# Second attention of a two-layer transformer step: row maxima by pairs of 64-row matmuls, one PSUM ring of six banks

## The chip, the cores and the metric

The kernel runs on one core of one Trainium2 chip. The metric is device time in microseconds (us) of one execution, less is better. The engines are TensorE (PE, with PEld for its weight loads), VectorE (DVE), ScalarE (ACT), GpSimd (POOL) and SyncE (SP, which issues most DMAs).

## What is computed

The reference is two layers on x[16, 512, 128]: each layer normalises, then adds an attention and a mixture of experts. The change lies in the attention of the second layer:

```python
b, n, _ = x.shape                      # 16, 512, 128; 16 heads of 8, 4 key heads
x_norm = _rms_norm(x, g)
q = (x_norm @ w_q).reshape(b, n, 16, 8).transpose(0, 2, 1, 3) * rf
k = (x_norm @ w_k).reshape(b, n, 4, 8).transpose(0, 2, 1, 3) * rf
v = (x_norm @ w_v).reshape(b, n, 4, 8).transpose(0, 2, 1, 3)
q5 = q.reshape(b, 4, 4, n, 8)          # query head = 4 * group + key head
qkt = jnp.einsum('brkqa,bkca->brkqc', q5, k) / sqrt(128)
attn = jax.nn.softmax(qkt, axis=-1)
s = jnp.einsum('brkqc,bkca->brkqa', attn, v)   # then s + s @ w_o
```

## The kernel before

The program has four parts, one after the other: first attention with routing, first experts, second attention with routing (`layer1_attention`), second experts. Inside a part the order of each engine's work is written out by hand, and engines wait for each other by counting semaphores.

Second attention treats one batch of 512 tokens at a time. q and k are split in three bf16 parts each; the nine products of parts are stacked along the contraction, 9 x 8 = 72 rows (`SROW`), in `qst` (queries) and `kex` (keys). Two more rows hold the negated row maximum in two bf16 parts against rows of ones (`KROWS` = 74). The stacks are filled by SyncE's DMAs from DRAM copies of the parts (`k_stack`, `q_stack`), the maximum's rows by `shift`.

A batch has 16 steps s. Group g = s // 4 is four query heads, kt = s % 4 a tile of 128 keys. In step s PE makes four score matmuls (`scores`, 128 keys x 512 queries, 74 rows, into `ps_e`), ACT takes their exponentials into `pt` (`exps`), and PE multiplies the exponentials of the step before with v (`values`, four heads side by side, fp32, into `ps_v`). A softmax needs each query's maximum first, so eight steps ahead (`AHEAD`) PE makes the same product the other way round (`score_max`, 128 queries x 512 keys, 72 rows, into `ps_mx`), and DVE reduces it to one number a query (`row_max`, into `mx`). After a group's 16 reductions `max_columns` transposes `mx`, DVE's `shifts` makes the two bf16 rows, and SyncE's `shift` puts them into `qst`.

`ps_mx` and `ps_e` are rings of three PSUM banks each:

```python
pe.wait_ge(exp_done, 64 * b + n + 3 - ring_back(p, n))   # L1757, before a score
pe.wait_ge(mx_done, 64 * b + n + 3 - ring_back(p, n))    # L1785, before a maximum
```

Between these, at fixed steps, PE does the work of other batches into one more bank `ps_j`: `x_rows` (s = 7, transposes), `project` (7 and 9), `k_columns`, `q_columns`, `token_rows`, `s_rows`, `s_project` (3), `ranks` (15), `max_columns`. DVE has `slots` (end of step 15), `choose` (0), `choose_index` (2), `statistics` (end of 2), `one_hot` (3), `moments`, `output` (4), `normalise`, `keep_x1`. `statistics` waits for GpSimd's `combine` of the batch two ahead (`comb_done`), which waits for rows gathered by GpSimd's indirect DMAs; these are released by counts of `pv`, the finished `values`.

Of the kernel before, what the change touches and what calls it, by code (L numbers as in the profile page):

```python
# [1110 lines left out]


def layer1_attention(nc, k, ys_d, base_d, meta_d, rf_d, rows2_d, qparts_d, kparts_d, we1_d):
# [6 lines left out]
    with ExitStack() as ctx:  # L1120
# [46 lines left out]
        ps_mx = ps("c_ps_mx", [P, RING, L])  # L1167
        ps_e = ps("c_ps_e", [P, RING, L])
# [21 lines left out]
        with nc.Block() as block:  # L1190

            @block.sync
            def _(sp):
# [17 lines left out]
                def k_stack(i, o):  # L1211

                    b, h, p = batch(i, o)
                    if not (isinstance(b, int) and b < 2):
                        sp.wait_ge(s_ps, 64 * (b - 1))
                        sp.wait_ge(mx_ps, 64 * (b - 1))
                    sp.wait_ge(k_out[p], 16 * (h + 1))
                    for a in range(3):
                        sp.dma_start(kex[PART * a:PART * (a + 1), p].rearrange("r c l -> r (c l)"),
                                     kparts_d[p].rearrange("j (d c) l -> d j (c l)", d=DH1)).then_inc(k_in[p], 16)  # L1220

                def q_stack(i, o):
# [3 lines left out]
                    for a in range(3):  # L1226
                        sp.dma_start(qst[PART * a:PART * (a + 1), p].rearrange("r c l -> r (c l)"),
                                     qparts_d[p, a].rearrange("(d c) l -> d (c l)", d=DH1).unsqueeze(1)
                                     .to_broadcast([DH1, 3, H1 * L])).then_inc(q_in[p], 16)

                def first_q_stack():

                    sp.wait_ge(q_out[0], 16)
                    for half, landed in ((0, q_half), (1, q_in[0])):
                        heads = slice(half * H1 // 2, (half + 1) * H1 // 2)
                        cols = slice(half * H1 * L // 2, (half + 1) * H1 * L // 2)
                        for a in range(3):
                            sp.dma_start(qst[PART * a:PART * (a + 1), 0, heads].rearrange("r c l -> r (c l)"),
                                         qparts_d[0, a].rearrange("(d c) l -> d (c l)", d=DH1)[:, cols].unsqueeze(1)
                                         .to_broadcast([DH1, 3, H1 * L // 2])).then_inc(landed, 16)  # L1240
# [46 lines left out]
            def _(pool):  # L1287
# [153 lines left out]
                pool.wait_ge(const_in, 32)  # L1441
# [589 lines left out]
```

## Time and profile before

| | us |
|---|---|
| median of 3 runs | 1664.69 (1663.28 to 1666.56) |
| profiled execution | 1668.29 |
| its span, first to last instruction | 1666.3 |
| PE busy | 1501.2 |
| DVE busy | 1174.1 |
| ACT busy | 941.1 |
| POOL busy | 844.8 |

A row of a timeline has start, duration, engine, line, operation, output<-inputs, count; one line's instructions that follow each other are merged, and [idle before <-releaser] says how long the engine had stood still and what ended it. A matmul's duration reaches beyond the start of the next one, so times between matmuls are read from start to start. fp32 matmuls have two records each, except transposes.

### The profile page before, as it was taken

To read this page: it belongs to the slowest core of one execution; us is meant where nothing else is said; L and a number is where in the kernel's file an instruction comes from. 1 tells how busy PE (TensorE), PEld (TensorE's weight loads), DVE (VectorE), ACT (ScalarE), POOL (GpSimd) and SP (SyncE) were. 2 spreads that over 40 slices of the span, in tenths; PEclk is the share of its full clock that TensorE was granted. 3 is DMA by queue.
4 is the path that set the end of the run, shared out by engine and by line. 5 is a ranking of instruction groups with operands and counts; after the bars stand their busy time and mean duration, and the time that the engine had idled before them with its cause. 6 is when DMAs were issued, how large, how long until landed. Compare 5 with 4: busy or idle time off the path is not lost. (4 is left out here: it accounts for less than half of the span.)

```text
span 1666.3 us, 29781 instructions
## 1 busy us (share of the span) xinstructions
PE 1501.2 (90%) x9488; PEld 778.2 (47%) x9488; DVE 1174.1 (70%) x3105; ACT 941.1 (56%) x1805; POOL 844.8 (51%) x989
## 2 busy tenths in 40 slices
PE   3999989969994389999999999999999999839996
PEld 1444444449994123333333333333333333239996
DVE  3677777753333568889888888989889999514443
ACT  2565555534442147777777777777777777712221
POOL 4788888834002563556555655556555621014443
PEclk9999999989997569999999999999999999969998
DMA  1111111179996221122112221122212210347771
GB/s 38 49 55 52 52 58 52 54 206 302 302 301 186 64 61 40 54 77 70 57 45 72 76 65 50 56 76 62 61 50 72 69 52 14 107 142 237 241 239 61
DMA packets 141520, 165.75 MB, mean 99 GB/s; under 512 B 28011, under 2 KB 114155, under 8 KB 140139
## 3 DMA queue, kind: packets, MB, share of 16 engines
q1 hardware_dynamic: 88932, 74.76, 15.6%
q10 hardware_dynamic: 38608, 58.62, 11.6%
q0 software_dynamic: 13824, 30.47, 6.0%
q8 instruction: 78, 1.28, 0.3%
q14 instruction: 78, 0.63, 0.1%
HBM read 111.93 MB, written 51.30 MB: 98 GB/s over the span
## 5 line engine op out<-in xcount | busy, mean ns | idle before, releaser
L1554 DVE TENSOR_REDUCE c_mx<-c_ps_mx 128x1 f32<-128x512 f32 x1024 | 648.4, 682 | 88.5 <-PE c_ps_mx L1786 85.2
L1460 ACT ACTIVATE c_pt<-c_ps_e 128x512 f32<-128x512 f32 x1024 | 555.4, 603 | 202.2 <-PE c_ps_e L1758 197.6
L1786 PE MATMUL c_ps_mx<-c_kex,c_qst 72*128 72x512 bf16 x1024 | 399.9, 393 | 19.9 <-DVE c_mx L1554 11.8
L1758 PE MATMUL c_ps_e<-c_qst,c_kex 74*128 74x512 bf16 x1024 | 390.4, 384 | 1.7 <-ACT c_pt L1460 1.6
L1771 PE MATMUL c_ps_v<-c_pt,c_vp 128*32 128x512 f32 x2048 | 275.3, 610 | 1.1 <-ACT c_pt L1460 0.7
L1297 POOL DMA_INDIRECT c_gy<-ys,mt x128 | 124.1, 969 | 280.5 <-PE c_ps_v L1771 133.5
L1786 PEld LDWEIGHTS c_ps_mx<-c_kex,c_qst 72*128 72x128 bf16 x1024 | 101.0, 99 | 335.0 <-DVE c_mx L1554 233.7
L1000 PE MATMUL f_ps_h<-f_xT,f_w 128*128 128x256 f32 x800 | 196.3, 385 | 0.2 <-DVE f_xT L1066 0.2
L560 ACT ACTIVATE a_pt<-a_ps_s,temp 128x1024 f32<-128x1024 f32 (+3 forms) x128 | 113.0, 884 | 94.4 <-PE a_ps_s L654 87.9
L502 POOL DMA_INDIRECT xs<-a_xn,a_meta x128 | 134.7, 1053 | 35.1 <-issue 32.6
L1000 PEld LDWEIGHTS f_ps_h<-f_xT,f_w 128*128 128x128 f32 x800 | 145.1, 194 | 15.9 <-issue 0.6
L1010 PEld LDWEIGHTS f_ps_y<-f_w,f_h 128*128 128x128 f32 x1120 | 143.6, 192 | 6.0
L1010 PE MATMUL f_ps_y<-f_w,f_h 128*128 128x128 f32 x1120 | 144.0, 275 | 0.0
L1390 POOL DMA_INDIRECT rows<-c_row,c_bsl x64 | 63.8, 998 | 155.5 <-PE c_ps_v L1771 124.2
L953 POOL DMA_INDIRECT out<-f_y,f_x x80 | 76.5, 956 | 117.1 <-DVE f_y L1084 104.6
L1758 PEld LDWEIGHTS c_ps_e<-c_qst,c_kex 74*128 74x128 bf16 x1024 | 100.5, 98 | 72.6 <-ACT c_pt L1460 16.7
L1031 ACT ACTIVATE f_h<-f_ps_h,f_w 128x256 f32<-128x256 f32 x160 | 68.3, 473 | 89.5 <-PE f_ps_h L1000 88.6
L1027 ACT ACTIVATE f_g<-f_ps_h 128x256 f32<-128x256 f32 x120 | 46.0, 383 | 123.5 <-PE f_ps_h L1000 104.3
L651 PE MATMUL a_ps_s<-a_qT,a_kT 32*128 32x128 f32 (+3 forms) x512 | 108.4, 501 | 0.3
L1088 DVE TENSOR_TENSOR f_y<-f_ps_y,f_w 128x256 f32<-128x256 f32 x80 | 33.9, 423 | 97.2 <-PE f_ps_y L1010 97.2
L1076 DVE TENSOR_TENSOR f_h<-f_ps_h,f_g 128x256 f32<-128x256 f32 x120 | 50.9, 424 | 67.1 <-ACT f_g L1027 67.1
L1771 PEld LDWEIGHTS c_ps_v<-c_pt,c_vp 128*32 128x32 f32 x2048 | 40.5, 108 | 109.8 <-ACT c_pt L1460 57.2
(225 smaller groups left out, 1905.3 us busy)
## 6 DMA issues: line engine op xcount, KB each, us to landing
f_w<-in_we ACTq DMA_DIRECT2D x80, 321.0 KB, 4.5
f_w<-in_we ACTq DMA_DIRECT2D x37, 576.0 KB, 4.8
c_qst<-qparts SPq DMA_DIRECT2D x45, 384.0 KB
f_x<-rows SPq DMA_DIRECT2D x40, 257.0 KB, 3.9
f_x<-xs SPq DMA_DIRECT2D x80, 128.0 KB, 4.5
ys<-f_y ACTq DMA_DIRECT2D x80, 128.0 KB, 4.4
qparts<-c_qp SPq DMA_DIRECT2D x16, 384.0 KB, 2.5
c_kex<-kparts SPq DMA_DIRECT2D x48, 96.0 KB
```

The costliest lines, as they stand in the source:

```text
L502: nc.gpsimd.indirect_dma_start(xs_d, bass.IndirectOffsetOnAxis(ap=meta[:, b % 2, c * NT + t:c * NT + t + 1], axis=0), xn[:, b % RX, t, :], ...
L560: nc.scalar.activation(pt[:, kt % 2, 2 * pr:2 * pr + 2, 0:n], ps_s[:, u % 2, :, 0:n], ACT.Exp, bias=k.temp[:, 3:4], scale=k.temp[:, 1:2]). ...
L651: nc.tensor.matmul(ps_s[:, u % 2, j, 0:L - kt * P], kT[r, b % 2, kt * P:(kt + 1) * P], qT[r, b % 2, kt * P:L], start=True, stop=False)
L953: nc.gpsimd.indirect_dma_start(ys_d, bass.IndirectOffsetOnAxis(ap=x[:, q, t, 2 * D:ROW].bitcast(U32), axis=0), y[:, q, t, :], None).then_i ...
L1000: last = nc.tensor.matmul(ps_h[u][:, n, :], w[q][:, col:col + P], xT[:, q % 2, :], start=True, stop=True)
L1010: last = nc.tensor.matmul(ps_y[q % 2][:, t * D:(t + 1) * D], h[:, q % 2, c, t * P:(t + 1) * P], w[q][:, col:col + D], start=c == 0, stop=c ...
L1297: nc.gpsimd.indirect_dma_start(gy[:, p, n, :], None, ys_d, bass.IndirectOffsetOnAxis(ap=mt[:, p, n:n + 1], axis=0)).then_inc(gathered[p], 16)
L1460: nc.scalar.activation(pt[:, s % 4, hl, :], ps_e[:, ring_bank(p, n)], ACT.Exp, scale=QSCALE).then_inc(exp_done, 1)
L1554: nc.vector.tensor_reduce(mx[:, g % 2, n % 16:n % 16 + 1], ps_mx[:, ring_bank(p, n)], AX, ALU.max).then_inc(mx_done, 1)
L1758: nc.tensor.matmul(ps_e[:, ring_bank(p, n)], kex[:, p, hl, kt * P:(kt + 1) * P], qst[:, p, HL * g + hl, :], start=True, stop=True).then_in ...
L1771: last = nc.tensor.matmul(ps_v[32 * hl:32 * (hl + 1), :], vp[:, p, kt, hl, :], pt[:, s % 4, hl, :], start=kt == 0, stop=kt == NT - 1)
L1786: nc.tensor.matmul(ps_mx[:, ring_bank(p, n)], qst[0:SROW, p, HL * g + hl, qt * P:(qt + 1) * P], kex[0:SROW, p, hl, :], start=True, stop=Tr ...
```

## The change

- A row maximum's matmul has 64 rows instead of 72: eight of the nine products of parts. Key heads 0 and 2 stand at partitions 0 to 63, heads 1 and 3 at 64 to 127. `score_max` now makes a pair of matmuls, one for each half of the partitions, into two neighbouring banks, and `row_max` reduces both in one instruction, two numbers a query. There are 512 pairs and 512 reductions where there were 1024 of each.
- The scores of the lower heads read rows 0 to 73 as before, those of the upper heads all 128: their ninth product and the maximum's rows lie at 0 to 9, and 10 to 63 are zeros, set once by DVE.
- `ps_e` and `ps_mx` are one tile `c_ps_s` of six banks: pair m in `m_bank(m)`, score n in `e_bank(n)`. A score now waits for `mx_done`, a pair for `exp_done`.
- Heads are reordered in the columns of the stacks; the stacks and the shift rows are filled by more and smaller DMAs (7 for 3, 4 for 2).
- PE's order in a step: pair, two scores, values, pair, two scores, other work.

```diff
+def e_bank(n):
+    return (4 * (n // 2) + 2 + n % 2) % 6
+def m_bank(m):
+    return 4 * (m - 2 * AHEAD) % 6
...
-        ps_mx = ps("c_ps_mx", [P, RING, L])
-        ps_e = ps("c_ps_e", [P, RING, L])
+        ps_e = ps_mx = ps("c_ps_s", [P, 6, L])
...
-                    for a in range(3):
-                        sp.dma_start(kex[PART * a:PART * (a + 1), p].rearrange("r c l -> r (c l)"),
-                                     kparts_d[p].rearrange("j (d c) l -> d j (c l)", d=DH1)).then_inc(k_in[p], 16)
+                    for par in range(2):
+                        base, cols = P // 2 * par, slice(par * KV1 // 2, (par + 1) * KV1 // 2)
+                        parts = kparts_d[p].rearrange("j (d c) l -> d j c l", d=DH1)[:, :, cols, :].rearrange("d j c l -> d j (c l)")
+                        for a in range(2):
+                            sp.dma_start(kex[base + PART * a:base + PART * (a + 1), p, cols].rearrange("r c l -> r (c l)"),
+                                         parts).then_inc(k_in[p], 16)
...
-                    nc.vector.tensor_reduce(mx[:, g % 2, n % 16:n % 16 + 1], ps_mx[:, ring_bank(p, n)], AX, ALU.max).then_inc(mx_done, 1)
+                    dve.wait_ge(mx_ps, 32 * b + m + 1)
+                    bank = m_bank(32 * b + m)
+                    nc.vector.tensor_reduce(mx[:, g % 2, 0:NT * HL].rearrange("p (a c) -> p a c", a=2)[:, :, m % 8],
+                                            ps_mx[:, bank:bank + 2, :], AX, ALU.max).then_inc(mx_done, 1)
...
                 nc.vector.memset(ones2[:], 1.0).then_inc(made, 1)
+                nc.vector.memset(kex[0:P // 2, :, KV1 // 2:KV1, :], 0.0).then_inc(made, 1)
+                nc.vector.memset(qst[0:P // 2, :, H1 // 2:H1, :], 0.0).then_inc(made, 1)
...
-                    pe.wait_ge(exp_done, 64 * b + n + 3 - ring_back(p, n))
-                    nc.tensor.matmul(ps_e[:, ring_bank(p, n)], kex[:, p, hl, kt * P:(kt + 1) * P],
-                                     qst[:, p, HL * g + hl, :], start=True, stop=True).then_inc(s_ps, 1)
+                    half = 32 * b + n // 2
+                    if half + 2 * AHEAD - 1 < 32 * NB:
+                        pe.wait_ge(mx_done, half + 2 * AHEAD + 2)
+                    else:
+                        pe.wait_ge(exp_done, 64 * b + n - 6 + 3)
+                    rows = SCORE_ROWS[hl % 2]
+                    nc.tensor.matmul(ps_e[:, e_bank(64 * b + n)], kex[rows, p, k_head(hl), kt * P:(kt + 1) * P],
+                                     qst[rows, p, q_head(g, hl), :], start=True, stop=True).then_inc(s_ps, 1)
...
+                    pair = 32 * b + m
+                    if pair >= 2 * AHEAD + 2:
+                        pe.wait_ge(exp_done, 2 * (pair - 2 * AHEAD - 1) + 2)
+                    else:
+                        pe.wait_ge(mx_done, max(pair, 2))
+                    for par in range(2):
+                        rows, hl = MAX_ROWS[par], 2 * (m // 4 % 2) + par
+                        last = nc.tensor.matmul(ps_mx[:, m_bank(32 * b + m) + par], qst[rows, p, q_head(g, hl), qt * P:(qt + 1) * P],
+                                                kex[rows, p, k_head(hl), :], start=True, stop=True)
+                    last.then_inc(mx_ps, 1)
...
                     for s in range(16):
+                        maximum(i, o, s, 0)
                         scores(i, o, s, 0)
-                        maximum(i, o, s, 0)
                         if s == 7 and nxt2:
                             free = x_rows(free, i, o + 2)
                         scores(i, o, s, 1)
-                        maximum(i, o, s, 1)
-                        scores(i, o, s, 2)
                         if s > 0:
                             values(i, o, s - 1)
                         elif prev:
                             values(i, o - 1, 15)
-                        maximum(i, o, s, 2)
+                        maximum(i, o, s, 1)
+                        scores(i, o, s, 2)
                         scores(i, o, s, 3)
-                        maximum(i, o, s, 3)
```

In `mx_done` and `exp_done` two counts are given at the start. So score n of half step h = n // 2 waits until the reduction of pair h + 15 is done, and pair h + 16 waits until the exponentials of half step h - 2 are.

**The order on PE.** Step 10 of the first batch, before. L1758 is a score, L1786 a maximum, L1771 the values, L1797 the transposes of another piece of work:

```order
L1758 MATMUL c_ps_e<-c_qst,c_kex 128x512 [waits c_exp]
L1786 MATMUL c_ps_mx<-c_kex,c_qst 128x512 [waits c_mx_done]
L1758 MATMUL c_ps_e<-c_qst,c_kex 128x512 [waits c_exp]
L1786 MATMUL c_ps_mx<-c_kex,c_qst 128x512 [waits c_mx_done]
L1758 MATMUL c_ps_e<-c_qst,c_kex 128x512 [waits c_exp]
L1771 MATMUL c_ps_v<-c_pt,c_vp 32x512 [waits c_exp]
L1771 MATMUL c_ps_v<-c_pt,c_vp 32x512 x3
L1786 MATMUL c_ps_mx<-c_kex,c_qst 128x512 [waits c_mx_done]
L1758 MATMUL c_ps_e<-c_qst,c_kex 128x512 [waits c_exp]
L1786 MATMUL c_ps_mx<-c_kex,c_qst 128x512 [waits c_mx_done]
L1797 MATMUL c_ps_j<-ident,c_ov 128x128 [waits c_ov_sb,c_prj_sb]
L1797 MATMUL c_ps_j<-ident,c_ov 128x128 x3
```

The same step after the change (L1835 is a maximum, L1801 a score, L1814 the values, L1847 the transposes):

```order
L1835 MATMUL c_ps_s<-c_kex,c_qst 128x512 [waits c_exp]
L1835 MATMUL c_ps_s<-c_kex,c_qst 128x512
L1801 MATMUL c_ps_s<-c_qst,c_kex 128x512 [waits c_mx_done] x2
L1814 MATMUL c_ps_v<-c_pt,c_vp 32x512 [waits c_exp]
L1814 MATMUL c_ps_v<-c_pt,c_vp 32x512 x3
L1835 MATMUL c_ps_s<-c_kex,c_qst 128x512 [waits c_exp]
L1835 MATMUL c_ps_s<-c_kex,c_qst 128x512
L1801 MATMUL c_ps_s<-c_qst,c_kex 128x512 [waits c_mx_done] x2
L1847 MATMUL c_ps_j<-ident,c_ov 128x128 [waits c_ov_sb,c_prj_sb]
L1847 MATMUL c_ps_j<-ident,c_ov 128x128 x3
L1835 MATMUL c_ps_s<-c_kex,c_qst 128x512 [waits c_exp]
```

Scores and maxima alternated; now two maxima stand together, then two scores, and the values stand between the step's first scores and its second pair. The maxima of a pair have one wait, now for the exponentials, and the scores wait for the reductions.

**The order on DVE.** Steps 1 to 3 of the first batch, before. L1554 is a reduction, L1611 `choose_index`, L1644 `statistics`:

```order
L1554 TENSOR_REDUCE c_mx<-c_ps_mx 128x1 [waits c_mx_ps] x4
L1611 MAX_INDEX c_ix<-c_mx,c_prj 128x8 x4
L1554 TENSOR_REDUCE c_mx<-c_ps_mx 128x1 [waits c_mx_ps,a_pool_fac]
L1554 TENSOR_REDUCE c_mx<-c_ps_mx 128x1 [waits c_mx_ps]
L1644 BN_STATS c_stats<-c_x 128x6 [waits c_rstd_r,c_comb]
L1644 BN_STATS c_stats<-c_x 128x6 x3
L1554 TENSOR_REDUCE c_mx<-c_ps_mx 128x1 [waits c_mx_ps,a_pool_ln]
L1554 TENSOR_REDUCE c_mx<-c_ps_mx 128x1 [waits c_mx_ps]
```

And after (L1591 is a reduction of two banks, L1649 `choose_index`, L1682 `statistics`, L1654 the start of `one_hot`):

```order
L1591 TENSOR_REDUCE c_mx<-c_ps_s 128x2 [waits c_mx_ps] x2
L1649 MAX_INDEX c_ix<-c_mx,c_prj 128x8 x4
L1591 TENSOR_REDUCE c_mx<-c_ps_s 128x2 [waits c_mx_ps,a_pool_fac]
L1682 BN_STATS c_stats<-c_x 128x6 [waits c_rstd_r,c_comb]
L1682 BN_STATS c_stats<-c_x 128x6 x3
L1591 TENSOR_REDUCE c_mx<-c_ps_s 128x2 [waits c_mx_ps,a_pool_ln]
L1654 CAST c_ixf<-c_ix 128x4
```

Where two reductions stood there is now one; the other work keeps its places between them.

**The order in SyncE's queue.** The start of a batch, before. L1219 fills the key stack, L1246 the maximum's rows, L1227 the query stack:

```order
L1219 DMA c_kex<-kparts 24x1x2048 [waits c_k_out1,c_mx_ps,c_s_ps]
L1219 DMA c_kex<-kparts 24x1x2048 x2
L1246 DMA c_qst<-c_shb 1x16x128 [waits c_sh_r]
L1246 DMA c_qst<-c_shb 1x16x128
L1227 DMA c_qst<-qparts 24x1x8192 [waits c_q_out1]
L1227 DMA c_qst<-qparts 24x1x8192 x2
L1246 DMA c_qst<-c_shb 1x16x128 [waits c_sh_r]
L1246 DMA c_qst<-c_shb 1x16x128
```

And after (L1235, L1239 and L1241 fill the key stack, L1279 the maximum's rows):

```order
L1235 DMA c_kex<-kparts 24x1x1024 [waits c_k_out1,c_mx_ps,c_s_ps]
L1235 DMA c_kex<-kparts 24x1x1024
L1239 DMA c_kex<-kparts 24x1024
L1235 DMA c_kex<-kparts 24x1x1024 x2
L1239 DMA c_kex<-kparts 16x1024
L1241 DMA c_kex<-kparts 8x1024
L1279 DMA c_qst<-c_shb 1x8x128 [waits c_sh_r]
L1279 DMA c_qst<-c_shb 1x8x128 x3
```

The maximum's rows stand behind seven DMAs of the key stack instead of three, and are four instead of two themselves.

## Rows read from the trace of the kernel before

**Rows 1.** The page, sections 1 and 2.

```profile
PE 1501.2 (90%) x9488; PEld 778.2 (47%) x9488; DVE 1174.1 (70%) x3105; ACT 941.1 (56%) x1805; POOL 844.8 (51%) x989
...
PEclk9999999989997569999999999999999999969998
```

**Rows 2.** Stretches of second attention; per engine busy us (instructions), then clock, DMA.

```profile
597.40:659.15 61.75, 58.07 (x293) 19.66 (x292) 46.02 (x101) 41.97 (x79) 33.06 (x39) 0.85 0.18 50
659.15:1356.04 696.89, 687.84 (x4114) 260.79 (x4111) 622.02 (x1470) 525.77 (x1015) 390.21 (x451) 1.00 0.22 63
1356.04:1431.30 75.26, 74.98 (x453) 26.93 (x449) 69.64 (x156) 54.55 (x104) 7.52 (x10) 1.00 0.11 33
1431.30:1452.84 21.54, 19.20 (x115) 4.99 (x112) 7.95 (x31) 18.31 (x36) 1.70 (x2) 1.00 0.55 177
```

**Rows 3.** PE in order of time (merged), one step: start, us, count.

```profile
903.35 0.38 PE L1758 MATMUL c_ps_e<-c_qst,c_kex 74*128 74x512 bf16 x1
903.66 1.07 PE L1771 MATMUL c_ps_v<-c_pt,c_vp 128*32 128x512 f32 x8
904.66 0.39 PE L1786 MATMUL c_ps_mx<-c_kex,c_qst 72*128 72x512 bf16 x1
904.88 0.38 PE L1758 MATMUL c_ps_e<-c_qst,c_kex 74*128 74x512 bf16 x1
```

**Rows 4.** All engines around 905 us: the reduction of the matmul at 904.66.

```profile
905.09 0.69 DVE L1554 TENSOR_REDUCE c_mx<-c_ps_mx 128x1 f32<-128x512 f32 x1 [0.62 <-PE c_ps_mx L1786]
```

**Rows 5.** PE, first attention: two 32-row matmuls, then a 128-row one.

```profile
300.97 0.49 PE L651 MATMUL a_ps_s<-a_qT,a_kT 32*128 32x384 f32 x2
301.39 0.23 PE L654 MATMUL a_ps_s<-causal,ident_b 128*128 128x128 bf16 x1
```

**Rows 6.** All engines, 574 us: a weight load released by a reduction.

```profile
573.37 0.69 DVE L1554 TENSOR_REDUCE c_mx<-c_ps_mx 128x1 f32<-128x512 f32 x1 [5.70 <-PE c_ps_mx L1786]
...
574.11 0.10 PEld L1786 LDWEIGHTS c_ps_mx<-c_kex,c_qst 72*128 72x128 bf16 x1 [0.83 <-DVE c_mx L1554]
```

**Rows 7.** DVE in order of time, 928 to 946 us.

```profile
928.87 0.18 DVE L1625 TENSOR_TENSOR c_pos<-c_ps_j,run 128x32 f32<-128x32 f32 x1
...
929.81 1.29 DVE L1554 TENSOR_REDUCE c_mx<-c_ps_mx 128x1 f32<-128x512 f32 x2
931.02 0.36 DVE L1605 MAX8 c_mx<-c_prj 128x8 f32<-128x8 f32 x4
931.42 2.48 DVE L1554 TENSOR_REDUCE c_mx<-c_ps_mx 128x1 f32<-128x512 f32 x4
...
940.15 0.87 DVE L1644 BATCH_NORM_STATS2 c_stats<-c_x 128x6 f32<-128x128 f32 x4 [0.99 <-POOL c_x L1312]
...
942.26 0.16 DVE L1616 CAST c_ixf<-c_ix 128x4 f32<-128x4 uint32 x1
...
942.77 1.28 DVE L1554 TENSOR_REDUCE c_mx<-c_ps_mx 128x1 f32<-128x512 f32 x2
```

**Rows 8.** PE: the other matmuls within a step.

```profile
630.00 0.60 PE L1797 MATMUL c_ps_j<-ident,c_xn 128*128 128x128 f32 x4
...
639.33 0.84 PE L1812 MATMUL c_ps_j<-w,c_xnT 128*128 128x200 f32 x4
...
942.03 1.06 PE L1872 MATMUL c_ps_j<-wo,c_sT 128*128 128x128 f32 x8
```

**Rows 9.** Line 1644, 659 to 1356 us: idle before it, by releaser.

```profile
  POOL c_x L1312: 6.3, 8
```

**Rows 10.** PE, last steps of second attention.

```profile
1441.85 0.39 PE L1758 MATMUL c_ps_e<-c_qst,c_kex 74*128 74x512 bf16 x1 [0.26 <-ACT c_pt L1460]
```

**Rows 11.** SyncE queue, DMA issues in batch 0.

```profile
609.17 2.14 SPq L1219 DMA_DIRECT2D c_kex<-kparts  x3
```

**Rows 12.** DVE at the start of second attention.

```profile
525.93 3.47 DVE L1693 MEMSET c_ones<- 2x4096 bf16 x1 [5.75 <-PEq L72]
...
537.15 1.23 DVE L1702 TENSOR_TENSOR c_gy<-c_gy,mt 128x1024 f32<-128x1024 f32 x1 [7.45 <-issue]
```

More of the change, by code:

```diff
@@ L1142, in layer1_attention @@
         kp = sb("c_kp", [32, 3, L], BF16)
-        qst = sb("c_qst", [KROWS, 2, H1, L], BF16)
-        kex = sb("c_kex", [KROWS, 2, KV1, L], BF16)
-        ones2 = sb("c_ones2", [2, 2 * KV1 * L], BF16)
+        qst = sb("c_qst", [P, 2, H1, L], BF16)
+        kex = sb("c_kex", [P, 2, KV1, L], BF16)
+        ones2 = sb("c_ones2", [2, KV1 * L], BF16)
         mx = sb("c_mx", [P, 2, P])
@@ L1225, in q_stack @@
                     sp.wait_ge(q_out[p], 16 * (h + 1))
[L1226 to L1229, printed above, removed]
+                    q_columns(p, 0, H1 // 2, q_in[p])
                 def first_q_stack():
                     sp.wait_ge(q_out[0], 16)
[L1234 to L1240, printed above, removed]
+                    q_columns(0, 0, H1 // 4, q_half)
+                    q_columns(0, H1 // 4, H1 // 2, q_in[0])
                 def shift(i, o, g):
@@ L1244, in shift @@
                     sp.wait_ge(sh_ready, 4 * b + g + 1)
-                    for n in range(2):
-                        sp.dma_start(qst[SROW + n:SROW + n + 1, p, HL * g:HL * (g + 1), :],
-                                     shb[:, g % 2, n, :]).then_inc(sh_in[g % 2], 16)
+                    for par in range(2):
+                        first = q_head(g, par)
+                        for n in range(2):
+                            row = SHIFT_ROW[par] + n
+                            sp.dma_start(qst[row:row + 1, p, first:first + 2, :],
+                                         shb[8 * par:8 * par + 8, g % 2, n, :]).then_inc(sh_in[g % 2], 16)
                 def body(i, o):
@@ L1266, in _ @@
                 sp.dma_start(rf[:], rf_d.rearrange("(t p) d -> p t d", p=P)).then_inc(const_in, 16)
-                sp.wait_ge(made, 1)
-                sp.dma_start(kex[SROW:SROW + 2], ones2[:]).then_inc(const_in, 16)
+                sp.wait_ge(made, 3)
+                for par in range(2):
+                    row = SHIFT_ROW[par]
+                    sp.dma_start(kex[row:row + 2, :, par * KV1 // 2:(par + 1) * KV1 // 2, :].rearrange("r p c l -> r p (c l)"),
+                                 ones2[:].rearrange("r (p m) -> r p m", p=2)).then_inc(const_in, 16)
                 load(0, 2)
@@ L1440, in _ @@
                 normal_rows(0, 1)
[L1441 removed]
+                pool.wait_ge(const_in, 48)
                 rotate(0, 1)
@@ L1739, in _ @@
                 for m in range(AHEAD):
-                    for j in range(4):
-                        row_max(0, 0, 4 * m + j)
+                    for j in range(2):
+                        row_max(0, 0, 2 * m + j)
                     if m == 3:
@@ L1925, in _ @@
                 for m in range(AHEAD):
-                    for j in range(4):
-                        score_max(0, 0, 4 * m + j)
+                    for j in range(2):
+                        score_max(0, 0, 2 * m + j)
                     if m == 2:
@@ L1985, in laid_out, with heads_last @@
 def laid_out(a):
-    def heads_last(w, heads):
-        return w.reshape(D, heads, DH1).transpose(0, 2, 1).reshape(D, heads * DH1)
+    def heads_last(w, order):
+        return w.reshape(D, len(order), DH1)[:, order].transpose(0, 2, 1).reshape(D, len(order) * DH1)
+    q_order = sorted(range(H1), key=lambda c: q_head(c // KV1, c % KV1))
+    k_order = sorted(range(KV1), key=k_head)
     def chunked(w):
```

80 lines of the change are left out of this document (48 added, 32 removed).

## The prediction

> **What bounds the kernel now.** I read the page first: TensorE (PE) is busy 90% of the span, VectorE (DVE) 70%, ScalarE (ACT) 56% [rows 1]. The change touches only the second attention, so I cut that out of the trace, with a batch counted from its first score matmul. The 13 middle batches take 696.89 us, 53.61 each, and PE is busy in 687.84 of them, DVE in 622.02; the granted clock is 1.00 [rows 2]. I call E a score matmul (L1758), M a maximum matmul (L1786), V the eight value records of a step, R a reduction (L1554). A step of before is E M E M E V M E M. M to the next E is 904.88 − 904.66 = 0.22 us, E to V is 903.66 − 903.35 = 0.31, V to M is 1.00 [rows 3]. So seven gaps of 0.22, one of 0.31 and one of 1.00 make 2.85 us, 45.6 for 16 steps. The rest of a batch is the other matmuls, issued one after another: two of 0.60, 0.84 and 1.06 are shown, of which the last 0.16 to 0.17 of each is its final matmul's tail and overlaps the next one [rows 8]. PE is the bound: it hardly stops, and what DVE makes it wait is small because both rings let it run on.
>
> **The change on PE.** An M of 72 rows becomes half of a pair of 64-row matmuls. The nearest row is the first attention's pair of 32-row matmuls: both lie in 0.49 us, where one alone would last almost as long, so such a pair runs at the same time; its successor of 128 rows starts 0.42 after it, where 2 x 384 columns at 2.4 GHz need 0.32 [rows 5]. So leaving a row-tiled pair costs some 0.09 us beyond the streaming, the same as going from E into V (0.31 against 0.22) [rows 3, 5]. I charge a pair 0.01 to its second half and 0.31 to the next E, and 0.31 from an E to a pair. The new step is pair, E, E, V, pair, E, E: 0.32 + 0.22 + 0.31 + 1.00 + 0.32 + 0.22 + 0.31 = 2.70. PE's own work falls by 0.15 a step only, not by the 0.44 of two matmuls. The Trainium skill, TensorEngine Tiling (Array Packing), puts "Up to 2×" on a contraction of 64 rows or fewer (Theoretical Speedup), and says that changing the tiling mode drains the engine (Key Properties). By the first alone a step would save 0.44, by both about what the rows give.
>
> **The change on the waits.** This decides it. All tiles now share one ring of six banks in the order pair, E, E, pair, E, E. Counting the waits in the diff: the first E of a half step needs the R of the half step before it (the bank of that pair), and a pair needs the exponentials of two half steps before. Call the two reductions of a step Ra and Rb. Then Rb of one step releases E0 of the next; E0, E1, V and the second pair follow it in program order on PE; and that pair feeds the next Rb. Nothing in this loop can be done ahead. Its length:
>
> - end of R to the matmul that it releases: 574.11 − (573.37 + 0.69) = 0.05 [rows 6]
> - E0 to E1 0.22, E1 to V 0.31, V to the pair 1.00 [rows 3], second half of the pair 0.01
> - M to the start of its R: 905.09 − 904.66 = 0.43 [rows 3, 4]
> - the R over two banks. No such R is in the trace. Above: twice the pitch of four reductions, 2 x (2.48 − 0.68)/3 = 1.20, plus the 0.09 by which the last overlaps, 1.29 [rows 7]; below: the 1.20. A DVE pass over 1024 elements took 1.23 [rows 12]; I take that.
>
> The sum is 3.25 us a step, 52.0 a batch. The DVE has only 2 x 1.14 = 2.28 of reductions in it, PE 2.70, so both now wait for each other. Before, three banks of M let PE be up to three matmuls ahead; now E queues behind R.
>
> What comes on top, since each step is the longer of the loop and its rival:
>
> - the four transposes of line 1797 between E0 and E1 in step 7: 0.60 − 0.16 = +0.44 [rows 8]
> - work between the last E of a step and the next pair is hidden up to a point. From the second pair PE needs 0.01 + 0.31 + 0.22 + 0.22 + x + 0.09 + 0.01 + 0.31 to E0, against 0.01 + 0.43 + 1.23 + 0.05 = 1.72 through R: x may be 0.55. Line 1812 (0.84 − 0.17 = 0.67) exceeds it by 0.12, twice; line 1872 (0.89) by 0.34; the transposes by nothing [rows 8]
> - DVE between Rb and the next Rb has 3.25 − 2.28 = 0.97 for other work. From step 15 to 0: L1625 to L1633, 929.81 − 928.87 = 0.94, and L1605, 0.40: +0.37. From step 2 to 3: L1644 0.87, L1616 to L1620 942.77 − 942.26 = 0.51: +0.41 [rows 7]. L1644 also waits for GpSimd's combination (0.99 us in this batch), 6.3 us over the 13 batches, 0.48 each [rows 7, 9]. The gathers in front of it are released by values the same number of steps earlier, and steps hardly change, so I keep it: +0.48
>
> A batch: 52.0 + 0.44 + 0.24 + 0.34 + 0.37 + 0.41 + 0.48 = 54.28, against 53.61: +0.67, for 13 batches **+8.7**.
>
> Batch 14 and the first eight steps of batch 15 took 75.26 [rows 2]. They lack most of the extra PE work, so PE was faster there (3.14 a step), but the loop is not: 24 x 3.25 + 0.37 + 2 x 0.34 = 79.05, **+3.8**. The last eight steps have no M. There E waited for ACT because it had three banks (0.26 in a row [rows 10]); with six it doesn't. PE then needs 3 x 0.22 + 0.31 + 1.00 = 1.97 a step, 15.8, plus some 2 of other work, of 21.54: **−3**.
>
> Batch 0 took 61.75 at a clock of 0.85 [rows 2]. Of its slow steps PE is the bound at 1.2 GHz, and some four of them gain twice 0.15: −1.2. The ordinary +0.67 stays. SyncE now issues seven DMAs in place of three for each stack, at 0.71 each [rows 11], and the shift rows of group 1 stand behind the k stack: 4 x 0.71 = 2.8 later, and here, unlike in later batches, the E that needs them comes within a few us. Together **+2.4**.
>
> The fill before batch 0: eight more issues stand ahead of the first pair, 5.7 us. The first R stood at 573.37 and the first E at 597.40, 24.0 later [rows 2, 6]; 16 reductions at 1.14 are 18.2 instead. 5.7 + 18.2 = 23.9: nothing. The memsets of c_kex and c_qst add 10240 − 2048 bf16 columns net to the 4096 of c_ones in 3.47 us: 6.9 more, 525.93 + 3.47 + 6.9 = 536.3, under the wait for gathered rows that ends at 537.15 [rows 12]: nothing, with 0.5 us in hand after two small memsets; should the new ones be slower by a tenth, a microsecond shows. Eight more shift DMAs and eight more stack DMAs a batch are 11 us of SyncE issue in 54; in a full batch they end steps before their use.
>
> Sum: 8.7 + 3.8 − 3 + 2.4 = +11.9. The profiled execution took 1668.29, its span 1666.3 and 2.0 around it, so 1680.2 in its terms; the median is 1664.69, 3.6 less: **1676.6**, say 1677. A measurement of this kernel tells about 0.2% (3.3 us) from no change.
>
> **The rivals.**
>
> - *PE's stream decides* (faster). If some link of the loop isn't there, say that the pairs' reductions run far enough ahead, 0.15 x 248 steps = 37 us are saved, and 3 at the end: about 1625. For it: PE busy 98.7% of the middle batches [rows 2]. Against it: the six banks are counted, and no order of the code breaks the loop. The skill's "Up to 2×" (same page) speaks for this side. 13%.
> - *The loop is 0.05 shorter* than its links read singly (R nearer 1.20, waits overlapping): 248 x 0.05 = 12 back, 1665, no change; from 0.07 less it is faster. 13%.
> - *The pair runs one after the other*: bf16 pairs of 64 rows are not in the trace. The loop gains 0.21: +52, 1729. Against it [rows 5]. 5%.
> - *The clock falls*. PE would be busy about 92% where it was 98.7. The page's slices at 8 and 9 tenths busy in the first attention show 9 for the clock [rows 1], and batch 0 paid 8.1 us for 0.85 [rows 2], 0.54 for each 0.01. At a mean of 0.98 it would be +1.1 a batch, 1693. 7%.
> - *As forecast*, 1667 to 1690: 62%.
>
> **How the numbers follow.** The forecast's own range is ±0.04 us on a loop of 248 rounds (±10), and ±3 for the start and end. The range 1653 to 1702 takes in the shorter loop and the clock, and leaves out the serial pair and PE's stream. Faster by over 0.2%: 13% and a third of the shorter loop, 17%. Within 0.2%: 10%. Slower: 73%.
>
> **What would show it.** In the profile after: two line-1835 matmuls starting 0.01 apart, and 0.31 to the next E (else the serial pair). A steady period of 3.2 to 3.3 us a step, with V starting at a fixed time after each Rb. R of two banks at 1.20 to 1.29. PE idle before L1801, released by DVE, some 0.4 us in most steps; DVE idle before L1591, released by PE, in most steps: both wait. If PE shows no idle time before L1801, the stream decides and I am wrong; if DVE shows none, R is longer than I think.

## The result, and the profile after

| | us | against before, same chip |
|---|---|---|
| median of 8 runs, before | 1665.99 (1663.28 to 1669.95) | |
| median of 8 runs, after | 1692.85 (1691.31 to 1695.01) | ratio 1.0161, 95% interval 1.0149 to 1.0173 |
| span of the profiled execution, after | 1691.1 | +24.8 |

The kernel became slower by 1.6%, 27 us, where the forecast had 12. The direction, the loop that slows it and the range held; the size did not, and the last eight steps moved the other way. The page of the changed kernel, its lines on PE and on the granted clock, and three of its costliest groups (count | busy us, mean ns | idle us before it, most of it ended by):

```profile
PE 1461.9 (86%) x9488; PEld 721.9 (43%) x9488; DVE 1147.2 (68%) x2595; ACT 936.3 (55%) x1805; POOL 846.3 (50%) x989
...
PEclk9999999989996589999999999999999999969998
...
L1591 DVE TENSOR_REDUCE c_mx<-c_ps_s 128x2 f32<-128x1024 f32 x512 | 617.7, 1222 | 142.7 <-PE c_ps_s L1835 138.1
...
L1801 PE MATMUL c_ps_s<-c_qst,c_kex 74*128 74x512 bf16 (+1 forms) x1024 | 314.2, 387 | 56.2 <-DVE c_mx L1591 48.2
L1814 PE MATMUL c_ps_v<-c_pt,c_vp 128*32 128x512 f32 x2048 | 274.5, 607 | 14.8 <-ACT c_ov L1502 7.4
```

PE has 39.3 us less work than in [rows 1] and the kernel is longer all the same. PE now stands still before the scores (L1801), until the reduction (L1591) is done, and DVE stands still before the reduction, 142.7 us, until the maxima (L1835) are. The clock differs in two slices at the start of second attention alone (there 7 and 6 tenths before, 6 and 8 now).

The same four stretches as in [rows 2], divided at the same events: first score of batch 0, of batch 1 and of batch 14, 0.15 us after the start of the last maximum, start of the last copy out of `ps_v`. Columns as in [rows 2].

```profile
597.40:661.11 63.71, 53.16 (x292) 14.86 (x293) 44.43 (x72) 41.01 (x79) 35.38 (x41) 0.89 0.17 50
661.11:1374.66 713.55, 665.13 (x4109) 218.30 (x4109) 599.39 (x1054) 520.84 (x1015) 390.11 (x450) 1.00 0.20 61
1374.66:1453.81 79.15, 72.26 (x442) 21.13 (x442) 65.94 (x105) 54.29 (x103) 7.32 (x9) 1.00 0.10 30
1453.81:1478.78 24.97, 19.25 (x117) 5.08 (x115) 8.03 (x30) 18.70 (x36) 1.92 (x2) 1.00 0.50 163
```

| stretch | before | after | difference | forecast |
|---|---|---|---|---|
| up to the first score | 597.40 | 597.40 | 0 | 0 |
| batch 0 | 61.75 | 63.71 | +2.0 | +2.4 |
| 13 middle batches | 696.89 | 713.55 | +16.7 | +8.7 |
| batch 14 and half of 15 | 75.26 | 79.15 | +3.9 | +3.8 |
| last eight steps | 21.54 | 24.97 | +3.4 | −3 |
| the rest | 213.5 | 212.3 | −1.1 | 0 |

The last two stretches meet behind the last maximum, and that no longer stands at the same place in its step: the first score of the last eight steps comes 0.07 after that point before, and 1.65 after it now. Before:

```profile
1431.37 1.02 PE L1758 MATMUL c_ps_e<-c_qst,c_kex 74*128 74x512 bf16 x3
```

After:

```profile
1455.46 0.59 PE L1801 MATMUL c_ps_s<-c_qst,c_kex 74*128 74x512 bf16 x2 [0.87 <-DVE c_mx L1591]
```

With that score as the border, batch 14 and half of 15 became longer by 5.5 us (75.33 to 80.80) and the last eight steps by 1.9 (21.47 to 23.32).

In the middle stretch PE is busy 665.13 of 713.55 us, 93%, where it was 98.7%, and the first score stands at 597.40 in both. Two rows of the table are off, the middle batches by 8.0 and the last eight steps by 6.4 (with that score as the border 4.9, and batch 14 and half of 15 by 1.7). With the rest's −1.1 and the small differences of the other rows they make the 12.9 us between the forecast's span difference and the measured one.

**The loop.** PE in order of time, from the values that step 10 issues to those of step 11, where nothing disturbs it (start, us, operation, count):

```profile
916.03 1.06 PE L1814 MATMUL c_ps_v<-c_pt,c_vp 128*32 128x512 f32 x8
917.03 0.39 PE L1835 MATMUL c_ps_s<-c_kex,c_qst 64*128 64x512 bf16 x2
917.35 0.61 PE L1801 MATMUL c_ps_s<-c_qst,c_kex 74*128 74x512 bf16 x2
917.80 0.60 PE L1847 MATMUL c_ps_j<-ident,c_ov 128*128 128x128 f32 x4
918.33 0.39 PE L1835 MATMUL c_ps_s<-c_kex,c_qst 64*128 64x512 bf16 x2
918.75 0.61 PE L1801 MATMUL c_ps_s<-c_qst,c_kex 74*128 74x512 bf16 x2
919.28 1.06 PE L1814 MATMUL c_ps_v<-c_pt,c_vp 128*32 128x512 f32 x8
```

DVE in the same step:

```profile
917.46 1.23 DVE L1591 TENSOR_REDUCE c_mx<-c_ps_s 128x2 f32<-128x1024 f32 x1 [0.63 <-PE c_ps_s L1835]
```

Values (L1814) start at 916.03; the second pair 1.00 later; its reduction 0.43 after that, lasting 1.23; the first score 0.06 after its end (918.75 − 918.69); the next values 0.53 after the score. From one start of the values to the next is 919.28 − 916.03 = 3.25 us, the forecast's loop to the hundredth. The two scores and the transposes between (917.35 to 918.33) cost nothing here.

**The waits** of the 13 middle batches (us in total, times, longest):

```profile
DVE c_mx L1591 <- PE c_ps_s L1835: 103.1, 181, 1.3
...
PE c_ps_s L1801 <- DVE c_mx L1591: 33.2, 94, 0.8
...
PE c_ps_v L1814 <- ACT c_ov L1502: 5.0, 13, 0.4
...
DVE c_stats L1682 <- POOL c_x L1348: 0.5, 1, 0.5
```

Both engines wait for each other, as the forecast said. PE's wait before the scores shows in 94 of the 208 steps and not in most: where a pair stands directly ahead, its record covers the wait (918.33 + 0.39, with the score at 918.75). Two rows are not as forecast: values wait for an ACT copy (`c_ov`, L1502) once in each batch, and `statistics` (L1682) waits for GpSimd 0.5 us in all, where [rows 9] had 6.3.

**Step 5**, where that copy is met; its values stand at 898.84. PE:

```profile
896.13 0.39 PE L1835 MATMUL c_ps_s<-c_kex,c_qst 64*128 64x512 bf16 x2
896.69 0.61 PE L1801 MATMUL c_ps_s<-c_qst,c_kex 74*128 74x512 bf16 x2 [0.17 <-DVE c_mx L1591]
...
898.84 1.06 PE L1814 MATMUL c_ps_v<-c_pt,c_vp 128*32 128x512 f32 x8 [0.39 <-ACT c_ov L1502]
```

ACT at the same time:

```profile
897.12 1.09 ACT L1496 ACTIVATE c_pt<-c_ps_s 128x512 f32<-128x512 f32 x2 [1.01 <-PE c_ps_s L1801]
898.09 0.60 ACT L1502 ACTIVATE c_ov<-c_ps_v 128x512 f32<-128x512 f32 x1
```

`c_ov` is the copy of a finished group out of `ps_v`; the values of a new group need it. It stands behind all four exponentials of step 4. Score 2 of step 4, the third of its four, starts at 896.69. Its exponential starts 0.43 later, that and the next and the copy end at 898.69, and the values start at 898.84: 2.15 after score 2. In the loop they start 1.93 after it (917.35 to 919.28). So in steps 5, 9 and 13 the way through ACT is longer than the way through DVE by 0.22, and the loop takes that on. Ahead of step 5 score 2 itself came late: 0.56 after its pair (896.13 to 896.69) in place of 0.32, waiting for DVE, and that 0.24 is passed on whole.

### The profile page after: what moved, and what is told of

It is laid out like the page before. It is cut to its first block and busy times, and to the rows that moved or that the text cites. A ratio compares the mean times of both kernels' runs of the same rounds, so it can differ in the third digit from the quotient of the medians.

```text
span 1691.1 us, 29532 instructions
## 1 busy us (share of the span) xinstructions
PE 1461.9 (86%) x9488; PEld 721.9 (43%) x9488; DVE 1147.2 (68%) x2595; ACT 936.3 (55%) x1805; POOL 846.3 (50%) x989
## 5 line engine op out<-in xcount | busy, mean ns | idle before, releaser
L1591 DVE TENSOR_REDUCE c_mx<-c_ps_s 128x2 f32<-128x1024 f32 x512 | 617.7, 1222 | 142.7 <-PE c_ps_s L1835 138.1
L1496 ACT ACTIVATE c_pt<-c_ps_s 128x512 f32<-128x512 f32 x1024 | 558.3, 600 | 245.3 <-PE c_ps_s L1801 245.2
L1801 PE MATMUL c_ps_s<-c_qst,c_kex 74*128 74x512 bf16 (+1 forms) x1024 | 314.2, 387 | 56.2 <-DVE c_mx L1591 48.2
L1814 PE MATMUL c_ps_v<-c_pt,c_vp 128*32 128x512 f32 x2048 | 274.5, 607 | 14.8 <-ACT c_ov L1502 7.4
L1835 PE MATMUL c_ps_s<-c_kex,c_qst 64*128 64x512 bf16 x1024 | 202.2, 394 | 14.5 <-issue 11.4
L1835 PEld LDWEIGHTS c_ps_s<-c_kex,c_qst 64*128 64x128 bf16 x1024 | 49.0, 93 | 282.7 <-ACT c_pt L1496 186.5
L1801 PEld LDWEIGHTS c_ps_s<-c_qst,c_kex 74*128 74x128 bf16 (+1 forms) x1024 | 60.5, 97 | 193.4 <-DVE c_mx L1591 127.2
L1814 PEld LDWEIGHTS c_ps_v<-c_pt,c_vp 128*32 128x32 f32 x2048 | 42.1, 108 | 125.5 <-ACT c_pt L1496 87.4
```

The source lines that it names most:

```text
L1496: nc.scalar.activation(pt[:, s % 4, hl, :], ps_e[:, e_bank(64 * b + n)], ACT.Exp, scale=QSCALE).then_inc(exp_done, 1)
L1591: nc.vector.tensor_reduce(mx[:, g % 2, 0:NT * HL].rearrange("p (a c) -> p a c", a=2)[:, :, m % 8], ps_mx[:, bank:bank + 2, :], AX, ALU.max ...
L1801: nc.tensor.matmul(ps_e[:, e_bank(64 * b + n)], kex[rows, p, k_head(hl), kt * P:(kt + 1) * P], qst[rows, p, q_head(g, hl), :], start=True, ...
L1814: last = nc.tensor.matmul(ps_v[32 * hl:32 * (hl + 1), :], vp[:, p, kt, hl, :], pt[:, s % 4, hl, :], start=kt == 0, stop=kt == NT - 1)
L1835: last = nc.tensor.matmul(ps_mx[:, m_bank(32 * b + m) + par], qst[rows, p, q_head(g, hl), qt * P:(qt + 1) * P], kex[rows, p, k_head(hl), : ...
```

## Experiments

The kernels below are the changed kernel with one edit each, the last two with two and three. A batch's length is the distance from its first exponential to that of the next, a mean over the 13 middle batches; it is 53.61 before and 54.89 after. "Tail" is the time from the start of the last reduction to the start of the last exponential, 19.3 before and 22.9 after.

| kernel | median us | ratio to before (95%) | batch | tail |
|---|---|---|---|---|
| after | 1692.85 | 1.0161 (1.0149 to 1.0173) | 54.89 | 22.9 |
| values behind the pair | 1660.55 | 0.996 (0.9942 to 0.9978) | 52.93 | 23.4 |
| copy after the second exponential | 1680.01 | 1.0078 (1.0057 to 1.0098) | 53.98 | |
| two one-bank reductions | 1708.37 | 1.0244 (1.0223 to 1.0266) | 55.84 | |
| transposes of step 7 moved | 1688.3 | 1.012 (1.0099 to 1.0141) | 54.45 | |
| last steps reordered | 1691.26 | 1.0165 (1.0136 to 1.0193) | 54.89 | 19.9 |
| values behind the pair, last steps reordered | 1654.57 | 0.9947 (0.9935 to 0.996) | 52.83 | 20.1 |
| the same, and the copy earlier | 1652.49 | 0.993 (0.9906 to 0.9954) | 52.74 | 20.3 |

The first five stood beside runs of before with medians of 1666.0 to 1666.5, the last three beside 1663.1; so the ratios compare, the medians of different rows less well.

### Values behind the second pair

The loop holds the eight value matmuls only because they stand between score 1 and the second pair. This takes them out of it and leaves PE's work as it is.

```diff
                         scores(i, o, s, 1)
+                        maximum(i, o, s, 1)
                         if s > 0:
                             values(i, o, s - 1)
                         elif prev:
                             values(i, o - 1, 15)
-                        maximum(i, o, s, 1)
                         scores(i, o, s, 2)
```

> PE's order in a step becomes pair, two scores, pair, values, two scores: only the values and the second pair change places. Theory A (the loop): in the changed kernel each step waits round reduction, two scores, values, second pair, reduction, 3.25 us long. With the values behind the pair the loop is 0.06 + 0.23 + 0.31 + 0.43 + 1.23 = 2.26 us, and PE's stream of 2.70 a step decides, with its other work (some 7 us a batch) now on the path: 50 to 51.5 us a batch in place of 54.9, about 1640 us in all. Theory B (throughput): six shared banks or DVE's amount of work (617.7 us of reductions) limit the steps; neither is changed by this, so it stays at 1685 to 1695. Theory C (ACT): values wait for exponentials and copies; since the values stand later, part of it goes, at most 1680.

Measured: 1660.55 us (1659.54 to 1661.5), a batch 52.93. The kernel gained 32 us of span on the changed one (1691.1 to 1659.1) and is now a little faster than before. So the loop with the values in it was what made the change slow; that the shared banks or DVE's amount of work limit the steps (theory B) falls. The one way through ACT that held the values (theory C) is worth 13 us of the 32, by the next run. The 32 us include it, since values that come late delay no reduction any more. The loop's rest, 0.06 + 0.22 + 0.32 + 0.43 + 1.23 = 2.26, is under PE's own 2.70 a step. But the expected 1640 us and a batch of 50 to 51.5 were not reached. By PE's stream it would be 53.61 − 16 x 0.15 = 51.2. What is left shows in the waits of this kernel from 660 to 1346 us:

```profile
PE c_ps_s L1801 <- DVE c_mx L1591: 20.3, 41, 1.2
...
DVE c_stats L1682 <- POOL c_x L1348: 7.6, 13, 1.0
...
PE c_ps_v L1814 <- ACT c_ov L1502: 2.5, 13, 0.2
```

20.3 us in 41 waits are 1.6 a batch, about what is missing. PE in order of time where one of them stands, step 3:

```profile
881.96 1.07 PE L1814 MATMUL c_ps_v<-c_pt,c_vp 128*32 128x512 f32 x8
883.83 0.61 PE L1801 MATMUL c_ps_s<-c_qst,c_kex 74*128 74x512 bf16 x2 [0.81 <-DVE c_mx L1591]
884.28 1.05 PE L1922 MATMUL c_ps_j<-wo,c_sT 128*128 128x128 f32 x8
```

DVE just ahead of it:

```profile
881.64 0.87 DVE L1682 BATCH_NORM_STATS2 c_stats<-c_x 128x6 f32<-128x128 f32 x4 [0.60 <-POOL c_x L1348]
882.55 1.23 DVE L1591 TENSOR_REDUCE c_mx<-c_ps_s 128x2 f32<-128x1024 f32 x1
```

The scores stand 0.81 behind a reduction that `statistics` made late, and `statistics` itself had waited 0.60 for GpSimd. It does so in all 13 middle batches of this kernel, 7.6 us in all, where the changed kernel had 0.5 and before 6.3. So the wait for DVE at this place is in part a wait for GpSimd's `combine`; no run here took it away.

### The copy after the second exponential

```diff
                         for hl in range(1, HL):
                             exps(i, o, s, hl)
-                        if s == 0 and prev:
-                            ov_copy(i, o - 1, 3)
-                        if s > 0 and s % 4 == 0:
-                            ov_copy(i, o, s // 4 - 1)
+                            if hl == 1 and s == 0 and prev:
+                                ov_copy(i, o - 1, 3)
+                            if hl == 1 and s > 0 and s % 4 == 0:
+                                ov_copy(i, o, s // 4 - 1)
```

> ACT copies the values' bank to SBUF (c_ov) after the second exponential of steps 0, 4, 8, 12 instead of after the fourth. In the trace of the changed kernel the values of steps 1, 5, 9 and 13 start 0.03, 0.46, 0.22 and 0.22 us later after their scores than the others. If it is the copy behind the last exponential that holds them (theory A), this goes: 0.9 us a batch, some 13 us in all, and 2 more in the last steps, where two values wait for c_ov for 1 us each: about 1678. If it is the exponentials themselves (theory B), the copy only delays them, and the time stays within 3 us of 1693.

Measured: 1680.01 (1679.33 to 1681.58), the batch 0.91 shorter. In the changed kernel the values of steps 5, 9 and 13 start 0.45, 0.22 and 0.22 later than 3.25 after the ones before (medians over the middle batches). Here these three are gone and step 1 is 0.02 shorter (0.32 over 3.25 became 0.29), 0.91 in all. PE in order of time in this kernel, four starts of the values, in steps 4 to 7:

```profile
891.21 1.07 PE L1814 MATMUL c_ps_v<-c_pt,c_vp 128*32 128x512 f32 x8
...
894.46 1.07 PE L1814 MATMUL c_ps_v<-c_pt,c_vp 128*32 128x512 f32 x8
...
897.71 1.07 PE L1814 MATMUL c_ps_v<-c_pt,c_vp 128*32 128x512 f32 x8
...
901.40 1.06 PE L1814 MATMUL c_ps_v<-c_pt,c_vp 128*32 128x512 f32 x8
```

894.46 and 897.71 stand 3.25 after the one before, step 5 included; step 7 has its 0.44 of transposes more. In this loop the place of one ACT instruction was worth 13 us, more than the whole forecast of the change for the middle batches.

### Two reductions of one bank each

```diff
-                    nc.vector.tensor_reduce(mx[:, g % 2, 0:NT * HL].rearrange("p (a c) -> p a c", a=2)[:, :, m % 8],
-                                            ps_mx[:, bank:bank + 2, :], AX, ALU.max).then_inc(mx_done, 1)
+                    for par in range(2):
+                        col = NT * HL // 2 * par + m % 8
+                        last = nc.vector.tensor_reduce(mx[:, g % 2, col:col + 1], ps_mx[:, bank + par], AX, ALU.max)
+                    last.then_inc(mx_done, 1)
```

> The reduction over two banks becomes two of one bank each, as before the change; all else as in the changed kernel. Theory A (the loop): the second one ends at 0.60 + 0.69 = 1.29 us after the start in place of 1.23, so each step grows by 0.06, and by 0.11 where DVE decides (three steps a batch): 1.1 us a batch, 16 us in all, about 1709. Theory B (PE's stream decides, and DVE has slack): no change. Theory C (DVE's throughput decides everywhere): 0.11 a step, 1.8 a batch, 28 in all, 1720.

Measured: 1708.37 (1706.53 to 1709.48), the batch 0.95 longer. DVE in order of time, a pair of the split reductions:

```profile
917.05 1.29 DVE L1593 TENSOR_REDUCE c_mx<-c_ps_s 128x1 f32<-128x512 f32 x2 [0.48 <-PE c_ps_s L1837]
```

1.29 in place of 1.23, and 16 x 0.06 = 1.0 a batch. By the starts of the values, the steps that the loop bounds grew by 0.06 each, those that start late through DVE's other work or the copy behind it by 0.10 to 0.16, and four, where PE's `project` (8 and 10), or the copy alone (9 and 13), is longer than the loop, by nothing. So time added to DVE on the loop appears in full, though DVE is busy for only 84% of the middle stretch of the changed kernel (599.39 of 713.55). It is also what the one instruction a pair was worth: some 15 us of the kernel.

### The transposes of step 7 moved behind the scores of step 6

```diff
                         scores(i, o, s, 0)
-                        if s == 7 and nxt2:
-                            free = x_rows(free, i, o + 2)
                         scores(i, o, s, 1)
...
+                        if s == 6 and nxt2:
+                            free = x_rows(free, i, o + 2)
                         if s == 7 and nxt2:
                             free = project(free, i, o + 2, 0)
```

> The four transposes of x (line 1847, 0.44 us) move from between the first two scores of step 7 to the end of step 6, behind that step's last score. Theory A: there the loop hides up to 0.55 us of PE work, so all 0.44 a batch goes: 13 batches and batch 0, 6 us, about 1687. Theory B (PE's work is on the path wherever it stands): no change, 1693.

Measured: 1688.3 (1686.1 to 1688.45), the batch 0.43 shorter. PE in order of time around the new place:

```profile
899.63 1.07 PE L1814 MATMUL c_ps_v<-c_pt,c_vp 128*32 128x512 f32 x8
...
901.40 0.60 PE L1847 MATMUL c_ps_j<-ident,c_xn 128*128 128x128 f32 x4
...
902.88 1.07 PE L1814 MATMUL c_ps_v<-c_pt,c_vp 128*32 128x512 f32 x8
```

Values to values is 3.25 with the transposes (901.40) between score 3 and the next pair. The same four matmuls cost 0.44 in the loop's PE part and nothing in the part where PE waits for the reduction anyway: the forecast's "up to a point" holds.

### The last eight steps reordered

Score 2 goes ahead of the values in the steps that have no pair any more.

```diff
                         scores(i, o, s, 1)
+                        late = s + AHEAD >= 16 and not nxt
+                        if late:
+                            scores(i, o, s, 2)
...
                         maximum(i, o, s, 1)
-                        scores(i, o, s, 2)
+                        if not late:
+                            scores(i, o, s, 2)
```

> In the last eight steps, which have no maxima, the values move back between the third and the fourth score, as before the change; the rest is the changed kernel. In its trace values there start every 2.56 us: two scores follow the values, and the next values wait for both exponentials (1.00 + 0.43 + 0.48 + 0.60 + 0.06). Theory A: with one score behind the values this is 1.00 + 0.42 + 0.60 + 0.06 = 2.08, so about 3.5 us less in all, near 1689. Theory B (the ring of six banks or ACT's amount of work, 4 x 0.48 and the copies, sets the tail): no change.

Measured: 1691.26 (1689.18 to 1693.44), where 1689 was expected. The medians can't tell 3 us apart here; the trace can. PE in the last steps of the changed kernel:

```profile
1459.13 1.07 PE L1814 MATMUL c_ps_v<-c_pt,c_vp 128*32 128x512 f32 x8 [0.99 <-ACT c_ov L1502]
...
1461.69 1.06 PE L1814 MATMUL c_ps_v<-c_pt,c_vp 128*32 128x512 f32 x8 [0.52 <-ACT c_pt L1496]
...
1464.26 1.06 PE L1814 MATMUL c_ps_v<-c_pt,c_vp 128*32 128x512 f32 x8
```

And with the scores reordered:

```profile
1460.10 1.07 PE L1814 MATMUL c_ps_v<-c_pt,c_vp 128*32 128x512 f32 x8 [0.50 <-ACT c_ov L1502]
...
1462.18 1.07 PE L1814 MATMUL c_ps_v<-c_pt,c_vp 128*32 128x512 f32 x8
```

Between these starts of the values it was 2.56 to 2.57 and is 2.08, and the tail is 3.0 shorter, 19.9. In the changed kernel two scores stood behind the values and the next values wait for both exponentials: 1.00 + 0.43 + 0.48 + 0.60 + 0.06 = 2.57. Before, one score stood behind them, and values mostly followed values after 2.40. 1459.13 also shows the copy again, 0.99 us of wait for `c_ov`.

### Both reorderings, and then the copy too

The second edit of this pair is the one of `c_ov` above, added to the first. The order in a step of the first:

```diff
                         scores(i, o, s, 1)
+                        late = s + AHEAD >= 16 and not nxt
+                        if late:
+                            scores(i, o, s, 2)
+                        maximum(i, o, s, 1)
                         if s > 0:
                             values(i, o, s - 1)
                         elif prev:
                             values(i, o - 1, 15)
-                        maximum(i, o, s, 1)
-                        scores(i, o, s, 2)
+                        if not late:
+                            scores(i, o, s, 2)
```

> The edit of the run order (values behind the second pair) and that of the tail together. If they are independent, as theory A has it, the 3.5 us come off the 1660.5 of order: 1657.

Measured: 1654.57 (1651.76 to 1657.58), ratio 0.9947 (0.9935 to 0.996), where 1657 was expected. The tail is 20.1, 3.3 shorter than with the values behind the pair alone: the two edits add up.

> order, the tail and the earlier copy of the values' bank (ov) together. In the trace of order values still wait for c_ov 13 times in the middle, 0.2 us each, and twice in the tail for 1 us; the start of the values is 0.2 late in one step in five. Theory A: 2 in the tail and 3 to 8 in the middle, 1647 to 1653. Theory B: in order PE's stream is the bound and ACT's waits hide behind DVE's in the heavy steps: no more than 3 us below ordertail.

Measured: 1652.49 (1650.44 to 1655.11), ratio 0.993 (0.9906 to 0.9954). The copy's place gave 13 us in the loop and about 2 here, too little to be told from nothing. The wait for it was 2.5 us in the middle batches in either of the other kernels with the values behind the pair. It is gone, but the pairs now wait 2.4 us, 13 times, for the exponentials that the copy went ahead of, and the waits for DVE and for GpSimd are 2.3 and 2.1 us longer than in the kernel without this edit (19.0 and 6.3), mostly by one wait for GpSimd of 2.3 us. From 660 to 1346 us:

```profile
PE c_ps_s L1801 <- DVE c_mx L1591: 21.3, 41, 2.5
...
DVE c_stats L1682 <- POOL c_x L1348: 8.4, 12, 2.3
...
PE c_ps_s L1835 <- ACT c_pt L1496: 2.4, 13, 0.2
```

This last kernel keeps the pairs and the one ring and is 0.7% faster than before. That DVE's work of steps 15 to 4, and GpSimd's `combine` within it, is what still holds it is read from the waits; moving that work was not tried.

## Why the prediction was right in direction and short in size

- **The loop**: right. The six banks' order makes reduction, two scores, values, pair a closed ring of 3.25 us a step, with links of 0.06, 0.22, 0.31, 1.00, 0.43 and 1.23. The run that takes the values out of it settles it: 32 us of span came back with the same work on PE.
- **The pair**: right. The two matmuls of 64 rows start together and the next starts 0.32 later; in the trace two stand at 917.03 and the next at 917.35. So the saving on PE is 0.15 a step by these gaps, and not the 0.44 of two matmuls. Where PE sets the pace, with the values behind the pair, the commonest distance from values to values, in steps with four transposes, is 3.16 and was 3.28 before, 0.12 less. By "Up to 2×" (the Trainium skill, TensorEngine Tiling (Array Packing), Theoretical Speedup) alone it would have been the 0.44; the same page's Key Properties, that a change of tiling mode drains the engine, agree with the gap of 0.32, where two scores stand 0.22 apart.
- **The reduction over two banks**: 1.23, right.
- **Start, batch 0, batch 14 and half of 15**: the totals are right within 0.5 us each, but by luck, since errors of opposite sign hide each other. At the start the first reduction came 4.1 us later (577.46), not 5.7, and the first score 19.9 after it, not 18.2. For batch 14 and half of 15 the forecast counted 24 whole steps, where the stretch ends 1.65 before the end of the 24th; and the 24 steps took 80.80, which is 2.8 over 24 x 3.25 and not 1.05. In batch 0 the first score of group 1 stands at 619.08 where it stood at 615.19, 3.9 later and not 2.8. Its rows are issued later, as forecast (615.24 to 617.91, before 611.36 to 612.55). But PE also stands still for 6.20 us ahead of it, because `statistics` waits for GpSimd, 5.99 us where it was 2.71; the forecast had nothing for that here. Both ways lead to the same time within 0.2 us. The two steps behind were 3.5 shorter than before, with a clock of 0.80 from 618 to 629 us where it was 0.63. DVE and then PE ahead of that score:

```profile
615.15 0.87 DVE L1682 BATCH_NORM_STATS2 c_stats<-c_x 128x6 f32<-128x128 f32 x4 [5.99 <-POOL c_x L1348]
```

```profile
617.34 1.03 PE L1801 MATMUL c_ps_s<-c_qst,c_kex 74*128 74x512 bf16 x2 [6.20 <-DVE c_mx L1591]
...
619.08 1.01 PE L1801 MATMUL c_ps_s<-c_qst,c_kex 74*128 74x512 bf16 x2 [0.16 <-DMA c_qst<-c_shb]
```

- **"What comes on top, since each step is the longer of the loop and its rival"**: here it failed. The forecast had 2.28 us a batch over 16 loops; the trace has 2.81. The terms that it had: transposes in step 7, 0.44 (forecast 0.44); `project`, 0.15 twice (0.12 twice); work from step 15 to 0, 0.37 (0.37); from step 2 to 3, 0.44 (0.41); `s_project` 0.10 (0.34; DVE's own delay at the same place covers most of it); GpSimd's wait nothing (0.48; the trace has 0.5 us in all thirteen; it comes back in all of them in the faster kernel with the values behind the pair, 7.6 us). The terms that it lacked: values behind the copy of `c_ov`, 0.91 in four steps, shown by the run that moves the copy; DVE's `choose_index` and `normalise` work in step 2, 0.18, and 0.08 in step 12 (both read from the trace of after, not tried). It had compared the loop with PE's rest and DVE's rest, never with the way through ACT, so the term that it lacked most is a path that it had left out. That missing 0.53, and 54.89 for the mean batch where the steady one is 54.81, is 0.61 a batch, 8.0 in thirteen. Two errors of opposite sign hid each other: 1.3 us missing and 0.7 too much.
- **The last eight steps, −3**: wrong in sign, +3.4, or +1.9 with the first score of these steps as the border in both kernels. The step "with six banks it doesn't wait, PE needs 1.97 a step" counted PE alone. The values wait for the exponentials of the scores directly behind the values before, which the new order made two instead of one. The run with the reordered scores gave the 3.0 back but came to a tail of 19.9 against 19.3 before, so a −3 was not there to be had by this.
- **From span to median**: the forecast took 3.6 us off, since before's profiled execution lay that far above its first three runs. Over eight runs it lay 2.3 above, and the changed kernel's 0.2 above (1693.01 against 1692.85). That is another 3 of the 16 us between 1677 and 1692.85.
- **The rivals**: PE's stream did not decide, nor was the loop shorter, nor the pair serial; the clock stayed at 1.00 in the middle batches with PE busy 93%.

## What to carry to other kernels

When one ring of buffers replaces two, write out the closed way of waits that it makes and move everything out of it that has no need to be there: with the same instructions on every engine, the place of eight matmuls was worth 32 us, and that of one copy 13 as long as the matmuls stood in the loop, 2 when they did not. To price such a loop, compare each of its steps with the way through every other engine, ACT's small copies too, and do the same for the last steps, where another engine takes over. Engines busy for 93% and 84% can bound each other; busy shares don't show it, the waits in both directions do.

## What the runs showed of the hardware

- A reduction over two banks (1024 fp32) lasts 1.22 us in the mean, two of 512 in a row 1.29.
- Two matmuls of 64 rows in the two halves start 3 or 4 ns apart, and the next of 74 rows 0.32 us after the first when it needn't wait; from a score to a pair it is 0.31 as well, where score to score is 0.22 to 0.23 (13 middle batches of the changed kernel).
- The links between engines are steady to a hundredth: matmul start to its reduction 0.43, reduction end to the matmul that it releases 0.06, so the undisturbed steps of the changed kernel repeat every 3.25 us.
